# Products of exponentials and values in two blocks a group instead of three

## The edit

The first block (units 0 to 3) stays. Units 4 and 5 (key tile 2) and units 6 to 9 (key tiles 3 and 1) become one block, which runs where the last one ran. `av_quad` sorts its products by key tile and head. Of the filler matmuls, the ffn stage has one fewer at its first tick and the moe stage one more at the second tick of its front. `HEADS_W` and the other lists of weights stay the same.

```diff
-    MXU, TU, QUADS = 11, 10, 3
+    MXU, TU, QUADS = 11, 10, 2
...
-    QUAD_END = (4, 6, 10)
+    QUAD_END = (4, 10)
...
-    WARM = dict(ffn=(1, 3, 0), attn0=(0, 2, 0), linear=(0, 2, 0), moe=(1, 0, 0), pre=(0, 0, 0), out=(0,), heads=(3, 3))
+    WARM = dict(ffn=(0, 3, 0), attn0=(0, 2, 0), linear=(0, 2, 0), moe=(1, 1, 0), pre=(0, 0, 0), out=(0,), heads=(3, 3))
```

## The computation

```python
q = (x @ wq).reshape(B, S, 16, 8).transpose(0, 2, 1, 3)
k = (x @ wk).reshape(B, S, 4, 8).transpose(0, 2, 1, 3)
v = (x @ wv).reshape(B, S, 4, 8).transpose(0, 2, 1, 3)
q = q * cos + _rotate_half(q) * sin
k = k * cos + _rotate_half(k) * sin
k = jnp.repeat(k, 4, axis=1)
v = jnp.repeat(v, 4, axis=1)
scores = jnp.einsum('bhqd,bhkd->bhqk', q, k) / jnp.sqrt(jnp.float32(8))
scores = jnp.where(causal, scores, -jnp.inf)
attn = jax.nn.softmax(scores, axis=-1)
out = jnp.einsum('bhqk,bhkd->bhqd', attn, v)
return out.transpose(0, 2, 1, 3).reshape(B, S, D) @ wo
```

## Where the time went without the edit

| | |
|---|---|
| runs of the kernel | 3848.12 us median (3835.88 to 3848.33) |
| the profiled execution | 3829.99 us, span 3828.3 us, mean granted clock 0.969 |
| PE busy | 3382.8 us (88%) |
| DVE busy | 2631.0 us (69%) |
| ACT busy | 1676.1 us (44%) |
| POOL busy | 1253.4 us (33%) |
| L821, products with the values, PE | 4096 matmuls, 365.8 us busy |
| L1363, row maxima, DVE | 1408 instructions, 848.3 us busy |
| L974, exponentials, ACT | 1280 instructions, 731.5 us busy |

### Profiler output for the unedited kernel

How to read it: one execution, slowest core, us unless ns; L and a number is a source line. 1 busy time by engine, 2 the same in 40 slices (tenths; PEclk the granted TensorE clock), 3 DMA queues, 4 the chain that set the end, 5 groups by cost and what they waited for, 6 DMA issues and landing times.

```text
span 3828.3 us, 73316 instructions
## 1 busy us (share of the span) xinstructions
PE 3382.8 (88%) x21685; PEld 2007.1 (52%) x21956; DVE 2631.0 (69%) x7331; ACT 1676.1 (44%) x3059; POOL 1253.4 (33%) x2324
## 2 busy tenths in 40 slices
PE   6889999899998998989989899998999989998887
PEld 4454555455554555545555455554555545555454
DVE  5685767757677576675777767777667676777664
ACT  2435344354443543435435444344443444443534
POOL 3224332343223432234323342233422334232333
PEclk8899999999999999999999999999999999999999
DMA  2110000100101001010010100101001010010000
GB/s 58 20 26 12 20 17 8 36 2 20 24 2 36 2 20 24 2 37 2 20 24 2 37 2 21 24 6 32 5 18 23 17 21 16 6 20 17 18 20 4
DMA packets 56729, 68.74 MB, mean 18 GB/s; under 512 B 7497, under 2 KB 52817, under 8 KB 54673
## 3 DMA queue, kind: packets, MB, share of 16 engines
q1 hardware_dynamic: 54384, 62.11, 8.0%
q10 hardware_dynamic: 1920, 1.57, 0.1%
HBM read 9.13 MB, written 4.19 MB: 3 GB/s over the span
## 4 chain that ended last, share of the span: by engine, by line
PE 61%; DVE 23%; issue 7%; ACT 4%; POOL 3%; ACTq 1%; DVEq 0%; DMA 0%; POOLq 0%; SPq 0%; another core or an unknown queue 0%
PE bank L725 7%; PE bank L719 7%; PE bank L821 7%; DVE nmax L1363 6%; PE bank L737 6%; PE bank L605 5%; PE bank L615 5%; PE bank L807 5%; PE bank L767 4%; PE bank L563 2%; PE bank L769 2%; DVE XN L1142 2%; DVE work L1304 1%; DVE XR L1142 1%; DVE stats L1118 1%
## 5 line engine op out<-in xcount | busy, mean ns | idle before, releaser
L1363 DVE TENSOR_REDUCE nmax<-bank 128x1 f32<-128x512 f32 (+3 forms) x1408 | 848.3, 637 | 285.6 <-PE bank L769 265.6
L974 ACT ACTIVATE work<-bank 128x512 f32<-128x512 f32 x1280 | 731.5, 598 | 523.9 <-PE bank L807 392.2
L1086 POOL TENSOR_SCALAR_AFFINE_SELECT work<-work 128x256 f32<-128x256 f32 (+1 forms) x1280 | 471.4, 371 | 1094.1 <-ACT work L974 1084.9
L1051 POOL TENSOR_TENSOR work<-work 128x512 f32<-128x512 f32 x384 | 494.8, 1291 | 771.0 <-DVE work L1304 635.2
L767 PE MATMUL bank<-Ks,Qs 128*128 128x128 bf16 (+3 forms) x1954 | 503.5, 304 | 77.4 <-DVE nmax L1363 62.3
L807 PE MATMUL bank<-Qs,Ks 128*128 128x128 bf16 (+3 forms) x1936 | 434.2, 302 | 55.1 <-DVE nmax L1363 41.1
L1304 DVE SCALAR_TENSOR_TENSOR work<-work,bank 128x512 f32<-128x512 f32 x384 | 262.9, 685 | 303.4 <-PE bank L725 272.3
L737 PEld LDWEIGHTS bank<-w,work 128*128 128x128 f32 x3072 | 391.9, 193 | 131.2 <-issue 102.5
L719 PE MATMUL bank<-xT,w 128*128 128x512 f32 x768 | 420.0, 629 | 29.7 <-ACT work L933 27.9
L725 PE MATMUL bank<-xT,w 128*128 128x512 f32 x768 | 408.6, 614 | 42.4 <-DVE work L1304 42.2
L930 ACT ACTIVATE work<-bank 128x512 f32<-128x512 f32 x384 | 227.9, 593 | 486.2 <-PE bank L719 486.2
(11 more groups left out here) (153 smaller groups left out, 4225.7 us busy)
## 6 DMA issues: line engine op xcount, KB each, us to landing
Qs<-Qs SPq DMA_DIRECT2D x64, 288.0 KB
Qs<-q_part SPq DMA_DIRECT2D x96, 128.0 KB
Ks<-k_part SPq DMA_DIRECT2D x288, 32.0 KB
Qs<-Qs SPq DMA_DIRECT2D x64, 96.0 KB
Xin<-in_x SPq DMA_DIRECT2D x16, 256.0 KB, 4.7
out_x<-X SPq DMA_DIRECT2D x16, 256.0 KB, 2.3
w<-in_w SPq DMA_DIRECT2D x3, 768.0 KB, 6.2
Qs<-nmaxT ACTq DMA_DIRECT2D x128, 12.0 KB
```

The source lines that it names most:

```text
L974: A(E[s][:, m % RING, :], bank[:, ring_bank(("t", (g, u)), s), :], ACT.Exp, scale=float(HD) ** -0.5).then_inc(e_ready[s].sem, 1)
L1051: G.tensor_tensor(gT[s][:, u % GR, :], upT[s][:, u % 2, :], h1T[s][:, u % 2, :], ALU.mult)\
L1086: G.affine_select(out=v, in_=v, compare_op=ALU.is_ge, fill=0.0, base=0, pattern=pat, channel_multiplier=-1).then_inc(e_masked[s].sem, 1)
L1363: V_.tensor_reduce(nmax[s][:, g % 2, heads[0]:heads[0] + c, t], src, AX_X, ALU.max, negate=True).then_inc(mx_used[s].sem, 1)
```

## Timing with the edit

Change in run time: -0.5%.

| | before | after |
|---|---|---|
| median of 6 executions | 3841.73 us (3833.82 to 3848.33) | 3822.51 us (3818.95 to 3825.54) |
| ratio | 1 | 0.995, 95% interval 0.9934 to 0.9966 |
| mean granted clock, profiled execution | 0.969 | 0.970 |

The change made the kernel 19 us faster, half a per cent. The profiled execution of the kernel before (3829.99 us) was faster than all six of its timed ones, so the two spans (3828.3 and 3820.9 us) show only 7.4 us of it. The profiles serve to see what changed within each group of instructions; the timed executions say how much it is worth.

A forecast was written before the change was run, and what follows sets the result against it. TensorE, 88% busy with 61% of the chain in the woven heads stage, was taken as the bound. With 12 to 19 us from blocks, 4 us from a mask wait and fillers balanced: 3848 less about 20, 3828 us; range 3802 to 3852.

The forecast's parts named there:

- The size of TensorE's saving: Products with the values, heads stage: each joined block saves 0.14 to 0.21 us, 18 to 27 us over 128 groups.
- How much reaches the end: Of TensorE's saving, the chain's 61% and part of the rest shorten the whole time: 12 to 19 us.
- The removed wait for a mask: Ahead of the value products, one of three mask waits goes; 4 us counted of 32.0 us in 25 places.
- Nothing new waits there: Exponentials' buffers for units 4 and 5 free later, but their next scores follow the joined block: no new wait.
- The fillers balance: 32 filler matmuls leave the ffn front and 32 enter the moe front: 7 to 9 us either way.

The follow-up runs named there:

- the joined kernel: Against the kernel before: second block joined to the last, two blocks a group, filler matmuls left as they were; 3823.34 us, ratio 0.9952.

## Afterwards

### Why the prediction was right, and where not

The change runs the products of exponentials and values in two blocks a group instead of three: the short second block (256 columns a strip) moves into the last one. The forecast was 3828 us, 20 us under a start of 3848 us, in a range of 3802 to 3852; measured were 3822.51 us against 3841.73, 19 us less, ratio 0.995 with an interval of 0.9934 to 0.9966. Direction and size held. The range was wide enough to hold the kernel before as well, and the ratio lies on the very line between the two outcomes that were given 0.47 (faster by over 0.5%) and 0.42 (within 0.5%). That the sum came within 1 us of the gain is partly luck: one of its terms was never there, another was too small, and a good part of the gain goes with a higher granted clock.

**The main cause** is the joined block. With it alone, the filler matmuls (products whose results nobody reads) left as they were, the kernel took 3823.34 us against 3841.16, 17.8 us less. What it saves is TensorE's time for starting and draining a block, and TensorE is the engine that most of the chain of waits lies on (61% of the span before, 59% after). The joined block takes 1.50 us where the two took 0.64 and 1.07, 0.21 us less, 128 of these blocks are gone, and the products are busy for 338.5 us instead of 365.8. A fourth block cut out of the last one took 0.21 us more again, 24.2 us in all, and the kernel went to 3876.62 us, 35 us up, beside a wait for ScalarE's copy of the output that grew by 17 us. The Trainium skill, TensorEngine Tiling (Array Packing), section Key Properties, says that changing the tiling mode drains TensorE. The traces agree: these products run as 128x32 between products of 128x128, and 0.21 us comes and goes with each such block, whereas the 384 and 128 columns within one block cost nothing extra (0.64, 1.07 and 1.50 us for 256, 512 and 768 columns).

That TensorE saves this time is shown; that this time alone makes the 17.8 us is not. Moving the second block to just ahead of the last one, with all three kept, took 9.9 us off. And with the joined block waiting first for the mask of its 256 columns only, the kernel took 3829.78 us, just 1.4 us less than that one (3831.22), with a block fewer in some 96 of 128 groups, the same waits for the mask (19.1 and 19.0 us) and nearly the same clock (0.9652 and 0.9647). So how much of the time is due to the number of blocks and how much to their place stays open.

**The size of TensorE's saving** was forecast as 18 to 27 us, since 0.07 us of the 0.21 seemed overlapped by the next work; this term was too small. The busy time of the products fell by 27.3 us, but that figure is counted to the end of each block and would fall so whatever overlaps. From start to start the joined block is 0.14 us shorter than the two, the lower end of what was forecast. What the forecast left out is the price ahead of a block: the score product of 512 columns before it keeps TensorE for 0.32 us, where the same product before another score product keeps it for 0.22. Together that is 0.24 us for each block and 30 us in all, an estimate from these rows. TensorE's whole busy time fell from 3382.8 to 3353.3 us with the joined block alone, 29.5 us.

**How much reaches the end** was forecast as 12 to 19 us of it. The joined block alone brought 17.8 us. Of the 30 us, 15.6 came back in that kernel as three waits: for the mask (32.0 to 37.4 us), of the scores for ScalarE's exponentials (8.1 to 14.9 us) and for DVE's maxima (62.3 to 65.7 us).

**The removed wait for a mask, counted at 4 us, failed.** Nothing of it was removed: all 25 waits for GpSimd's mask stood ahead of the last block, and the joined block still waits there (36.7 us after 32.0). The waits of one line had been shared out over its three blocks without looking which block had them. With three blocks and the second put just ahead of the last, these waits fell to 19.0 us and the kernel took 3831.22 us, 9.9 us less than before: the short block fills the wait. So joining gives up one gain for another. With the joined block and its wait split, so that the 256 columns run first, the waits fell to 19.1 us as well, but the kernel took 3829.78 us; the two gains did not add up.

**"Nothing new waits there"** held for the exponentials' buffers, and missed the PSUM banks that the scores are written to. A block is time in which ScalarE empties them. With the second block gone from its old place, the scores' wait for ScalarE grew by 7.6 us (8.1 to 15.7); 3.9 us of it, in 20 waits, lie behind that place, where none was before, the rest ahead of it. With the second block joined to the first instead, which takes the first away from the place where ScalarE copies the turned maxima and issues their transfer, this wait grew to 44.8 us and the kernel took 3860.84 us, 19.5 us slower than before with one block fewer. Its mean granted clock was also the lowest of all, 0.9605, which by the line below goes with some 14 us of the 19.5.

**The fillers balance** held: with them moved alone the kernel took 3838.51 us, ratio 0.9992, interval 0.9979 to 1.0005.

**What stays open** is the part of the granted clock. Within 20 executions of the kernel before, one thousandth less mean clock goes with 2.4 us more time (a line fitted to them; 2.8 us in 17 others). They average 0.966, the joined kernel 0.969 and the changed one 0.970, so by these lines some 7 to 11 of the 18 to 19 us go with the clock and 8 to 11 are there at equal clock. That is an association: no run held the clock fixed. The line of 2.4 us puts the kernel with the split wait 13 us under the kernel before at equal clock, the one with the late second block 12 us and the joined one 9 us. These lie too close together, for executions that scatter by 2 to 3 us about the line, to rank the three, but they show no gain of the joined kernel over the late second block. Why the joined kernel keeps the higher clock was not found.

### What to carry to other kernels

Products in a narrower tile than their neighbours on TensorE cost a start and drain for each block of them, here 0.21 us by two block lengths in the timeline (0.64 us for 256 columns, 1.07 for 512). Read it from the starts too, of the product ahead of the block and of the one behind it (here some 0.24 us), and count the blocks. Before a block is moved or joined, look at what it covers: ask of each place which wait stands ahead of it and what another engine does meanwhile. The waits of a line must be split by its forms or places before any part of them is counted as gained. A saving of TensorE's time, even a sure one, is an upper bound: it can come back as waits, and a run that keeps the waits alike and changes only the number of blocks says more than a sum.

### What the runs showed that was not expected

The place of a block was worth as much as the block: one block fewer was 17.8 us faster when the second joined the last and 19.5 us slower when it joined the first. And kernels whose instructions hardly differ settle at different mean granted clocks: 0.9605 with the second block joined to the first, 0.9647 with the second block late, 0.9652 with the split wait, 0.966 before, 0.9668 with four blocks, 0.969 and 0.970 with the joined block. The Trainium skill, TensorE: Matmul & The Clock Gate, section What's actually happening, describes two levels, 1.2 and 2.4 GHz, set by how busy the engine has been. The rows agree in the two levels: in the kernel before the granted clock fell to half in 46 stretches, 242 us in all.
